# Finer first step tables, another load order and other banks in an attention and mixture kernel on eight cores

### Which function is being tuned?

```python
xn = _layernorm(x, axis=-1)
# attention: H = 32 query heads, G = 8 key/value heads, D = 128
q, k, v = xn @ Wq + bq, xn @ Wk + bk, xn @ Wv + bv
q, k = _rope(q, pos), _rope(k, pos)
scores = einsum('bgrsd,bgtd->bgrst', qg, k) / sqrt(D)
scores = where(causal, scores, finfo.min)
ctx = einsum('bgrst,bgtd->bgrsd', softmax(scores), v)
attn = ctx @ Wo + bo
# ffn: E = 8 experts of rank 16
base = xn @ W_base.T + b_base
adapted = softmax(xn @ W_gate.T) - sigmoid(xn @ W_thr.T + b_thr) / 8
weights = where(adapted >= 0, adapted, 0); weights /= their sum (or 1)
moe = einsum('nd,erd->ner', xn, A) * weights, times B, times 2
out = x + attn + base + moe
```

### What was edited?

The start gets 96 steps of its own instead of 24, and its tables are written anew, as are those of the other groups. The input rows are the first loads, the identity the fourth, and the first K weights and the threshold bias come later. The turned mask goes to the third ring bank instead of the bank of `attended`; turned rows 8 and 9 go to `scores` instead of `summed_out`. The second and third root on ScalarE wait for the root before. Waits are added for the moved banks.

```diff
--- before.py
+++ after.py
@@ -44,6 +44,7 @@
 NC = len(CHUNKS)
 EARLY = 3
 STEPS = 24
+FIRST_STEPS = 96
 RING = 3
 ROT = 3
 PARTS = 3
@@ -58,64 +59,64 @@
 
 
 
-SCORE_AT = (0, 0, 3, 3, 5, 7, 11, 17)
-PROJ_AT = (1, 6, 8, 19)
-V_AT = (4, 13)
-TURN_AT = (10, 11, 17, 21, 23, 24, 24, 26, 29, 30)
-ATTEND_AT = (19, 19, 22, 24, 24, 28, 29, 30, 30, 31)
-OUT_AT = (34, 42, 43, 44)
-
-MAX_AT = (0, 0, 3, 3, 5, 10, 14, 15)
-NORM_AT = (1, 4, 5, 5, 11, 15, 15, 21)
-CROSS_AT = (2, 10, 12, 22)
-V_LOW_AT = (5, 18)
-P_LOW_AT = (14, 14, 20, 22, 23, 24, 25, 27, 32, 33)
-CTX_LOW_AT = (23, 35)
-
-EXP_AT = (1, 6, 6, 6, 8, 14, 15, 17)
-V_HIGH_AT = (7, 15)
-P_HIGH_AT = (14, 14, 16, 17, 20, 21, 28, 28, 31, 33)
-CTX_HIGH_AT = (17, 33)
-ROT_HIGH_AT = (8, 11, 15, 27)
-WO_HIGH_AT = (27, 36, 36, 40)
-WQ_HIGH_AT = (6, 12)
-WK_HIGH_AT = (18,)
-WV_HIGH_AT = (15,)
-
-ROTATE_AT = (0, 2, 8, 17)
-ROT_LOW_AT = (3, 13, 16, 21)
-WO_LOW_AT = (22, 29, 33, 39)
-WQ_LOW_AT = (1, 4)
+SCORE_AT = (0, 0, 1, 1, 4, 7, 12, 18)
+PROJ_AT = (1, 6, 10, 20)
+V_AT = (3, 14)
+TURN_AT = (10, 11, 19, 21, 23, 24, 24, 26, 29, 30)
+ATTEND_AT = (20, 20, 22, 24, 25, 26, 29, 31, 32, 32)
+OUT_AT = (34, 43, 44, 44)
+
+MAX_AT = (0, 1, 3, 4, 7, 10, 14, 18)
+NORM_AT = (6, 7, 7, 7, 12, 16, 18, 19)
+CROSS_AT = (3, 10, 14, 20)
+V_LOW_AT = (8, 18)
+P_LOW_AT = (14, 14, 18, 20, 23, 25, 26, 30, 31, 33)
+CTX_LOW_AT = (23, 34)
+
+EXP_AT = (0, 0, 0, 3, 8, 13, 16, 17)
+V_HIGH_AT = (6, 16)
+P_HIGH_AT = (14, 15, 16, 19, 20, 23, 23, 26, 31, 32)
+CTX_HIGH_AT = (19, 32)
+ROT_HIGH_AT = (15, 15, 18, 21)
+WO_HIGH_AT = (17, 25, 35, 40)
+WQ_HIGH_AT = (5, 14)
+WK_HIGH_AT = (22,)
+WV_HIGH_AT = (18,)
+
+ROTATE_AT = (2, 4, 11, 22)
+ROT_LOW_AT = (6, 9, 21, 24)
+WO_LOW_AT = (24, 27, 32, 33)
+WQ_LOW_AT = (2, 20)
 WK_LOW_AT = (22,)
-WV_LOW_AT = (20,)
-
-LOAD_WQ_AT = (5, 7)
-LOAD_WK_AT = (15,)
-LOAD_WV_AT = (19,)
+WV_LOW_AT = (22,)
+
+LOAD_WQ_AT = (5, 10)
+LOAD_WK_AT = (13,)
+LOAD_WV_AT = (21,)
 LOAD_RESIDUAL_AT = 6
-LOAD_WO_AT = (16, 16, 31, 34)
-
-
-X_TURN_AT = (2, 6, 7, 9, 9, 9, 14, 15, 15, 16)
-FIRST_PROJ_AT = (6, 9, 10, 20)
-FIRST_V_AT = (18, 24)
-STATS_AT = (2, 5, 5, 6, 8, 8, 10, 11)
-X_LOW_AT = (0, 1, 13, 13, 13, 15, 18, 18, 21, 22)
-FIRST_CROSS_AT = (9, 17, 20, 22)
-FIRST_V_LOW_AT = (22, 24)
-X_NORM_AT = (3, 3, 4, 4, 6, 7, 10, 13)
-X_HIGH_AT = (0, 1, 3, 4, 4, 5, 12, 13, 14, 19)
-FIRST_HIGH_AT = (1, 2, 3, 5, 20, 21)
-FIRST_ROT_HIGH_AT = (5, 14, 19, 24)
-FIRST_V_HIGH_AT = (19, 21)
-VARIANCE_AT = (6, 14)
-FIRST_ROOT_AT = (2, 6)
-ROOT_AT = (6, 16)
-FIRST_LOW_AT = (0, 4, 2, 6, 10, 13)
-FIRST_ROTATE_AT = (4, 8, 10, 21)
-MASK_TURN_AT = 3
-MASK_COPY_AT = 4
-FIRST_ROT_LOW_AT = (6, 9, 10, 21)
+LOAD_WO_AT = (16, 22, 36, 38)
+
+
+X_TURN_AT = (3, 4, 39, 48, 48, 56, 64, 68, 80, 80)
+FIRST_PROJ_AT = (12, 59, 63, 88)
+FIRST_V_AT = (77, 83)
+STATS_AT = (8, 20, 24, 28, 34, 34, 54, 60)
+X_LOW_AT = (0, 0, 51, 60, 65, 65, 73, 75, 75, 84)
+FIRST_CROSS_AT = (38, 72, 72, 91)
+FIRST_V_LOW_AT = (78, 90)
+X_NORM_AT = (16, 20, 20, 24, 56, 56, 60, 62)
+X_HIGH_AT = (0, 0, 20, 24, 33, 35, 60, 60, 70, 88)
+FIRST_HIGH_AT = (4, 24, 19, 44, 56, 92)
+FIRST_ROT_HIGH_AT = (56, 60, 76, 92)
+FIRST_V_HIGH_AT = (68, 88)
+VARIANCE_AT = (28, 61)
+FIRST_ROOT_AT = (12, 41)
+ROOT_AT = (31, 66)
+FIRST_LOW_AT = (0, 20, 0, 24, 55, 65)
+FIRST_ROTATE_AT = (4, 26, 32, 69)
+MASK_TURN_AT = 12
+MASK_COPY_AT = 38
+FIRST_ROT_LOW_AT = (46, 48, 55, 69)
 
 
 GATE_AT = (2, 5)
@@ -143,7 +144,13 @@
 
 
 def first(g, s, at):
-    return [k for i, k in due(g, s, at) if i == -1]
+
+    now = s if g < 0 else FIRST_STEPS + g * STEPS + s
+    return [k for k, step in enumerate(at) if step == now]
+
+
+def steps_of(g):
+    return range(FIRST_STEPS if g < 0 else STEPS)
 
 
 def of_group(g, s, at):
@@ -185,10 +192,10 @@
 
 
 STAGES = (slice(0, QT), slice(QT, QT + TC), slice(QT + TC, XT))
-FIRST_LOADS = (("ident", 0), ("xq", 0), ("xq", 1), ("mask", 0), ("wq0", 1), ("wq0", 0), ("x", 0),
-               ("x", 1), ("wk", 0), ("x", 2), ("bias", 0), ("qtable", 0), ("wq", 1), ("x", 3),
-               ("wv", 0), ("bthr", 0), ("table", 0), ("wv", 1), ("wk", 1), ("wq", 2),
-               ("table", 1))
+FIRST_LOADS = (("xq", 0), ("xq", 1), ("wq0", 1), ("ident", 0), ("mask", 0), ("wq0", 0), ("x", 0),
+               ("x", 1), ("x", 2), ("wq", 1), ("qtable", 0), ("bias", 0), ("x", 3), ("wk", 0),
+               ("wv", 0), ("wq", 2), ("table", 0), ("wk", 1), ("wv", 1), ("table", 1),
+               ("bthr", 0))
 FIRST_WEIGHTS = (("q", 0), ("k", 0), ("q", 1), ("v", 0), ("q", 2), ("k", 1))
 
 
@@ -196,7 +203,7 @@
 
     jobs = []
     for g in range(-1, GROUPS + 1):
-        for s in range(STEPS):
+        for s in steps_of(g):
             jobs += [u for u in fill(g, s) if u[0] not in ("turn", "base", "moe")]
             jobs += [("pt", c) for c in of_group(g, s, TURN_AT)]
     return jobs
@@ -266,7 +273,7 @@
         ring = ctx.enter_context(nc.psum_tensor("ring", [P, RING, CH], f32))
         attended = ctx.enter_context(nc.psum_tensor("attended", [P, CH], f32))
 
-        mask_turned = attended[:, 0:P]
+        mask_turned = ring[:, RING - 1, 0:P]
         roots = attended[:, P:P + 5 * XT].rearrange("p (a t) -> p a t", a=5)
         summed_out = ctx.enter_context(nc.psum_tensor("summed_out", [P, QT, HID], f32))
 
@@ -396,7 +403,7 @@
             return xnT[:, :, :, (t - QT) * P:(t - QT + 1) * P]
 
         def turned(t):
-            return (summed_out if t in (2, 3) or t >= 6 else scores)[:, t % 2, :]
+            return (summed_out if t in (2, 3, 6, 7) else scores)[:, t % 2, :]
 
         def crossed_row(u):
             return prob[:, ST * HID:] if u == 1 else crossed[:, :]
@@ -659,8 +666,11 @@
 
             def first_root(n):
                 of = STAGES[n]
-                act.wait_ge(eps_ready, 1)
                 act.wait_ge(var_ready, n + 1)
+                if n == 0:
+                    act.wait_ge(eps_ready, 1)
+                else:
+                    act.wait_ge(rstd_ready, n)
                 act.activation(roots[:, 0, of], moments[:, of, 1], ACT.Ln, bias=eps[:, :])\
                     .then_inc(log_ready, 1)
                 act.wait_ge(log_ready, n + 1)
@@ -794,7 +804,9 @@
                 dve.wait_ge(proj_done, u + 1)
                 if u >= ROT:
                     dve.wait_ge(rot_lo, u - ROT + 1)
-                if u == 2:
+                if u == 0:
+                    dve.wait_ge(mask_done, 1)
+                elif u == 2:
                     dve.wait_ge(rotated, 1)
                 elif u > 2:
                     dve.wait_ge(rotated, u)
@@ -1004,6 +1016,8 @@
                 if at >= RING:
                     before_kind, before_n = order[at - RING]
                     pe.wait_ge(freed[before_kind], before_n + 1)
+                elif at == RING - 1:
+                    pe.wait_ge(mask_ready, 1)
                 return bank(kind, n)
 
             def product(to, lhs, rhs, first=True, last=True):
@@ -1020,9 +1034,7 @@
                     pe.wait_ge(xqn_ready, t + 1)
                 else:
                     pe.wait_ge(xn_ready, t - QT + 1)
-                if t >= 8:
-                    pe.wait_ge(x_lo, t - 1)
-                elif t >= 4:
+                if t >= 4:
                     pe.wait_ge(x_lo, t - 3)
                 for k in range(KT):
                     mm = pe.matmul(turned(t)[:, k * P:(k + 1) * P], x_row(t)[:, k * P:(k + 1) * P],
@@ -1071,6 +1083,8 @@
                 g, t = divmod(n, ST)
                 if t == 0:
                     pe.wait_ge(rot_lo, g * UNITS + 3)
+                if n == 0:
+                    pe.wait_ge(x_lo, XT)
                 if t == TC:
                     pe.wait_ge(rot_lo, g * UNITS + 4)
                 if n:
```

### Where does the old version spend its time?

The page is one execution under the profiler, slowest core; times in us unless marked ns, Lnnn a source line. Parts: engine busy times, 40 slices in busy tenths (PEclk is TensorE's granted clock), DMA queues, the critical chain, the costliest instruction groups (busy, mean ns, idle before and its releaser), DMA issues.

```text
span 361.3 us, 5907 instructions; the slowest of 8 cores (358.3 to 361.3 us)
## 1 busy us (share of the span) xinstructions
PE 338.5 (94%) x2113; PEld 303.8 (84%) x2113; DVE 275.5 (76%) x579; ACT 189.4 (52%) x372; POOL 202.9 (56%) x136
## 2 busy tenths in 40 slices
PE   0578999999999999999999999999999999998996
PEld 0567998898988998898989998898989898996784
DVE  2686688987987868777896888677887788678752
ACT  2376345565465545545645637454635556565450
POOL 0246847584394646863594538754684449745440
PEclk9989999999999999999999999999999999999999
DMA  7933314022122011241031011241050103721101
GB/s 171 321 106 97 114 55 145 2 91 76 39 87 90 31 58 23 96 146 60 0 117 59 31 59 58 66 141 58 0 175 32 59 3 87 204 89 29 58 2 58
DMA packets 12972, 28.84 MB, mean 80 GB/s; under 512 B 1552, under 2 KB 1808, under 8 KB 12944
## 3 DMA queue, kind: packets, MB, share of 16 engines
q1 hardware_dynamic: 12944, 28.47, 24.9%
HBM read 27.94 MB, written 0.52 MB: 79 GB/s over the span
## 4 chain that ended last, share of the span: by engine, by line
PE 89%; DVE 6%; ACT 2%; DMA 1%; issue 1%; POOL 0%; SPq 0%; ACTq 0%
PE ring L1011 39%; PE attended L1011 14%; PE scores L1011 13%; PE summed_out L1011 12%; PE ring L1097 8%; DMA wo_raw<-in_xq 1%; DVE crossed L820 1%; DVE gate L895 1%; DVE prob L846 1%; PE scores L1028 1%; ACT prob L675 1%; DVE rot L817 1%; PE summed_out L1028 1%; ACT xnT L613 0%; DVE gate L884 0%
## 5 line engine op out<-in xcount | busy, mean ns | idle before, releaser
L860 DVE TENSOR_TENSOR probT<-ring,probT 128x512 fp32r<-128x512 f32 (+1 forms) x80 | 49.9, 634 | 39.9 <-ACT probT L613 39.9
L560 POOL TENSOR_TENSOR rot<-rot,crossed 128x512 f32<-128x512 f32 x31 | 41.8, 1350 | 56.5 <-DVE crossed L820 56.5
L613 ACT ACTIVATE probT<-ring 128x512 fp32r<-128x512 f32 (+1 forms) x80 | 42.2, 547 | 57.6 <-PE ring L1097 57.6
L1011 PE MATMUL attended<-probT,v 128*128 128x512 f32 (+3 forms) x288 | 64.3, 354 | 0.0
L700 ACT ACTIVATE prob<-prob,row_max 128x128 f32<-128x128 f32 (+3 forms) x64 | 49.5, 774 | 25.3 <-DVE row_max L846 25.1
L1011 PE MATMUL scores<-kT,qT 128*128 128x512 f32 (+4 forms) x288 | 60.8, 346 | 2.1 <-DVE row_max L846 2.1
L1011 PEld LDWEIGHTS scores<-kT,qT 128*128 128x128 f32 x288 | 47.4, 189 | 7.6 <-DVE row_max L846 2.2
L531 POOL TENSOR_TENSOR wq_parts<-wq_raw,wq_parts 128x1024 fp32r<-128x1024 f32 x15 | 37.1, 2473 | 28.5 <-ACT wq_parts L613 28.5
L854 DVE TENSOR_SCALAR prob<-prob,row_inv 128x128 f32<-128x128 f32 (+3 forms) x64 | 49.1, 767 | 2.3
L1011 PE MATMUL ring<-xqT,wq_parts 128*128 128x256 f32 x360 | 48.3, 293 | 2.6 <-POOL wq_parts L538 2.6
L1011 PEld LDWEIGHTS attended<-probT,v 128*128 128x128 f32 x288 | 45.3, 189 | 6.2 <-DVE probT L860 2.1
(11 more groups left out here) (101 smaller groups left out, 408.5 us busy)
## 6 DMA issues: line engine op xcount, KB each, us to landing
wq_raw<-in_wq SPq DMA_DIRECT2D x14, 512.0 KB, 3.8
wo_raw<-in_wo SPq DMA_DIRECT2D x28, 256.0 KB, 2.7
prob<-in_x SPq DMA_DIRECT2D x4, 512.0 KB, 9.1
wk_raw<-in_wk SPq DMA_DIRECT2D x8, 256.0 KB, 3.2
wv_raw<-in_wv SPq DMA_DIRECT2D x4, 512.0 KB, 4.5
cos_sin<-in_tables SPq DMA_DIRECT2D x2, 512.0 KB, 9.6
wq_raw<-in_wbase SPq DMA_DIRECT2D x2, 512.0 KB, 4.0
wq_raw<-in_wo SPq DMA_DIRECT2D x2, 512.0 KB, 3.4
```

The source lines that it names most:

```text
L560: pool.tensor_tensor(rot[:, u % ROT, :], rot[:, u % ROT, :], crossed_row(u), ALU.add).then_inc(rotated, 1)
L613: return act.activation(to, source, ACT.Copy)
L860: dve.tensor_tensor(probT[:, c % PARTS, LO, 0:n], bank("pt", c)[:, 0:n], probT[:, c % PARTS, HI, 0:n].bitcast(f32), ALU.subtract)\
L1011: mm = pe.matmul(to, lhs[a], rhs[b], start=first and n == 0, stop=last and n == 2)
```

### How fast was the old version?

| what | us |
|---|---|
| median of three runs | 363.42 |
| profiled execution, its time | 363.4 |
| span of its slowest core (core 5) | 361.3 |
| spans of all cores | 358.3 to 361.3 |
| TensorE matmul busy | 338.5 (94%) |
| TensorE weight loads busy | 303.8 (84%) |
| VectorE busy | 275.5 (76%) |
| ScalarE busy | 189.4 (52%) |
| GpSimd busy | 202.9 (56%) |

### What was expected?

TensorE was taken as the bound in the steady part. Gains of 0.4 + 0.2 + 1.6 + 0.3 + 1.1 = 3.6 us, less some 0.5 us of other waits, gave about 3.1 us: 363.4 to 360.3 us, range 358.8 to 362.2.

### Did it help?

The edit cost 1.3% of the run time.

The changed kernel takes 367.64 us (median of 4 runs, 367.13 to 368.92) beside 363.42 us; the ratio is 1.0129 with the interval 1.0113 to 1.0146. One run of the kernel before (403.81 us) and two of the first experiment's nine (396.71 and 397.94 us, the clock of some cores down to 0.83) were slow runs and are left out of the figures. The profiled execution took 368.08 us; its slowest core is core 6 with a span of 366.0 us.

What follows compares the result with a forecast made beforehand.

Steps and rivals of the forecast that it cites:

- the steady part: Middle of the kernel: TensorE busy for 40.00 of 40 us, so new tables can lose but hardly win there.
- all new waits in VectorE's order together: Whole kernel: some 0.5 us of the 3.6 us gain expected back by other waits in VectorE's order.
- the strongest way to the other side: Eight groups: later VectorE norms and maxima add about 0.6 us each, 8 x 0.6 less 3.1, giving 365.1 us; slower 0.10.
- The start, 2.5 us: Start and first group: 0.4 rows first, 0.2 mask turn moved, 1.6 bank waits gone, 0.3 normalized-row wait shortened.
- the input rows issued ahead of the identity: Kernel start: with the rows issued before the identity load, TensorE starts about 0.4 us earlier.
- The waits of 1.07 and 0.56 us for banks: First group: TensorE's waits for rows whose banks (summed_out) are still being read go, 1.6 us.
- The wait of 2.06 us for normalized rows: After the first projection: only 0.3 us goes, since VectorE must still finish four low parts before the K projection.
- the start's gain stands by itself: Start and first group: 0.4 + 0.2 + 1.6 + 0.3 counted straight into the slowest core's gain.
- The clock, 1.1 us: Core 5 at 24 to 28 us: less idle time mostly removes the granted-clock dip, about 1.1 us of the slowest core.
- The end: End of the kernel: gating steps stay where they are, and the 1.8 us wait for the row maximum is left.

Runs made afterwards that it cites:

- the first experiment: Changed kernel with the tables of the eight groups put back as in the kernel before, its start still changed: 361.94 us, ratio 0.9971.

### Why was the prediction wrong, point by point?

The forecast was 360.3 us (358.8 to 362.2), 0.85 for faster; measured 367.64 against 363.42 us.

The main cause, shown: in each group of the changed kernel, GpSimd's subtract of 128x1024 (the low part of a query weight unit) begins 0.09 us ahead of VectorE's norm of 128x512, and the norm takes 2.60 instead of 0.49 us. The V low part that stands behind it frees a ring bank too late, and TensorE waits 1.17 us for it in each of six groups (7.0 us in the trace). A group takes 40.9 us where it took 39.5, and on a core without a clock fall, from the fourth to the sixteenth and last K projection, 242.57 us where it was 234.27: 8.3 us lost. In the last group the same overlap makes TensorE wait 1.45 us for a row maximum. Up to the fourth K projection that core gained 4.86 us, after the last it took 0.66 us more, and so its span is 4.1 us longer.

With ScalarE's copy that releases the subtract put one step later, so that the norm begins first, the kernel took 357.24 us and a group 39.5 us again. With the subtract in four pieces, and the same order and overlap, it took 359.23 us, a group 39.5 us, and the norm 0.93 us. The kernel before with such an overlap made in it took 369.45 us beside 363.14 us.

This is the case of the Trainium skill, page "SBUF — State Buffer", section "Who interferes with whom": a VectorE `tensor_scalar` in a mode with two ports, and a GpSimd instruction, take one shared port pair for a whole instruction, whoever is first, and the other stands still. The traces agree: with GpSimd first the norm ends 0.29 us after the subtract (166.26 against 165.97 us); with the norm 0.19 us ahead it is the subtract that grows, from 2.40 to 2.58 us; and with the subtract in four pieces the norm ends 0.28 us after the first of them. The wider norms behave alike: in the middle groups of core 6 of the changed kernel those of 128x768, 128x896 and 128x1024 that began during a GpSimd instruction ended 0.4, 0.5 and 0.55 us after its end, and took 1.6, 1.5 and 1.55 us, where undisturbed ones of the same shapes took 0.62, 0.69 and 0.76 us.

- **That the steady part, the eight groups, can lose by new tables but hardly win.** Right, and it was the part that decided. The step that failed is the next one: the sum of the forecast gave all new waits in VectorE's order together 0.5 us, and in place of that term the runs show 8.3 us in six groups and about 1.5 us in the last, by the overlap. That TensorE was busy for 40.00 of 40 us says nothing of the margin: in the kernel before, the norm of 128x512 was 0.19 us away from this overlap in each group, and its trace showed norms that already met it, as one of 128x896 in 1.52 us where one of 128x1024 took 0.83.
- **A wait of about 0.6 us in each group, since VectorE's norms and maxima stand later, and so 365.1 us.** This was given as the strongest way to the other side, and 0.10 for slower. That TensorE would wait for VectorE once in a group was right. The mechanism and the size were not: the group lost 1.4 us, and not because of the position on VectorE, as the kernel of 357.24 us has the same VectorE order. GpSimd does not stand in that argument at all.
- **The start, 2.5 us.** The direction was right and the size too small: 4.86 us on core 4, which had no clock fall before or after, to the fourth K projection. TensorE's first turn came at 7.86 instead of 9.55 us. Of these 1.69 us the forecast had 0.4, for the input rows issued ahead of the identity; VectorE's statistics of the second input row also began at 4.59 instead of 6.21 us. This differs by core; on core 6 the row was late (statistics at 6.53 us) and its first turn came only at 9.80 us. The waits of 1.07 and 0.56 us for banks went as forecast. The wait of 2.06 us for normalized rows, of which 0.3 us were to go, left waits of 0.86 and 0.52 us for them, and one of 0.41 us before the K projection came up. The first projection took 4.36 instead of 4.95 us, which the forecast did not have; why is not shown.
- **That the start's gain stands by itself.** Wrong. With the start changed and the groups' tables as before, the kernel took 361.94 us beside 363.14 us: 1.2 us gained, less than the forecast's 2.5 us and than the 4.86 us by which the start of the changed kernel is shorter on core 4. A wait of 2.4 us for a row maximum came up in the first group, as VectorE stood at a norm whose exponential was missing.
- **The clock, 1.1 us.** Before, the granted clock fell to 0.54 (near the lower level, 1.2 GHz) after TensorE's idle 2.07 us on core 5, while core 4 idled 2.06 us at the same place without a fall. In the profiled execution of the changed kernel seven cores had no such fall, as forecast; core 1 still fell to 0.50 at 20 to 22 us, after waits of 0.84 and 0.99 us, and has a mean of 0.995.
- **The end.** Left as it was in the forecast; after the last K projection it took 0.7 us more on core 4 (59.54 against 58.88 us). The new tables as such made it shorter: with the norm first it was 57.9 us on every core.

### What carries over to other kernels?

Before tables are changed that only give an order, list the pairs of VectorE `tensor_scalar` and GpSimd instructions that stand close to each other, with the gap between their starts. Here the norm began 0.19 us ahead in the kernel before and 0.09 us behind in the changed one, and that turned a cost of 0.18 us for GpSimd into one of 2.1 us for VectorE. Two cures are shown: an order on a third engine that lets the short instruction begin first, and the long GpSimd instruction cut in pieces. A group of instructions whose mean grows with no change of its shapes, as the norms from 767 to 1053 ns, is the sign to look for.

### What did the runs show that I had not expected?

- An overlap costs VectorE nearly the whole GpSimd instruction (2.1 us of 2.40), while the reverse costs GpSimd only 0.18 us, as the norm is short. Who is first decides.
- With the subtract of 128x1024 cut into four of 128x256, GpSimd's work took 3.02 instead of 2.40 us, the norm's turn among it, and the kernel was 2.0 us slower than with the order turned. That is not the price of cutting: the subtract of the last group was left whole in this run, its overlap stayed, and the end after the last K projection was 1.7 us longer (59.6 against 57.9 us).
- The new tables of the groups were no worse than the old ones but for this overlap: a group takes 39.5 us with either, and with the norm first the whole change gains 5.9 us (357.24 beside 363.14 us).
- A start that is faster by nearly 5 us can be worth 1.2 us with the tables that fitted the slower one. One late exponential brought a wait of 2.4 us, and on six of eight cores a lower granted clock behind it (mean 0.995).
